# Moving the sign test to GpSimd and the eviction to ScalarE in the weight binarization of a sandwich layer

### Which function is being tuned?

```python
x = x + _layernorm(attn(_layernorm(x), W_Q, W_K, W_V, W_O, ...))
x = x + _layernorm(ffn(_layernorm(x), weight, bias))

def binarize_weight(w):                    # weight: 2048 x 2048
    alpha = jnp.mean(jnp.abs(w), axis=1, keepdims=True)
    bw = jnp.where(w >= 0, 1.0, -1.0) * alpha
    return jax.lax.stop_gradient(bw - w) + w
def ffn(x, weight, bias):
    return jnp.einsum('bsi,oi->bso', x, bw) + bias
```

### What was edited?

The sign test of each tile runs on GpSimd, behind the sum of absolute values; VectorE's write of the binarized rows waits for it and for the transposes of the tile before. The evictions of both banks run on ScalarE, and the waits of their readers are changed to ScalarE's counter. The place of the load in the program is the same: it is the first GpSimd instruction of each tile.

```diff
@@ emit_bw_tile(t)
         fw_t = p.op("gpsimd", lambda e, t=t, fpar=fpar: e.dma_start(
             fwst[fpar], fw_h.ap()[t * 128:(t + 1) * 128, :]),
             wait=wait, inc=FWs[fpar], incn=16)
...
-        p.drain("vector")
-        p.op("vector", lambda e, fpar=fpar: e.tensor_scalar(
-            fwst[fpar], fwst[fpar], 0.0, None, ALU.is_ge))
+        p.drain("gpsimd")
+        gp_ge = p.op("gpsimd", lambda e, fpar=fpar: e.tensor_scalar(
+            fwst[fpar], fwst[fpar], 0.0, None, ALU.is_ge),
+            wait=[("DV", dv_as)], inc="GP")
         p.drain("vector")
         dv_bw = p.op("vector", lambda e, fpar=fpar: e.tensor_scalar(
             v_sb[:], fwst[fpar], twoal[:, 0:1], negal[:, 0:1],
-            ALU.mult, ALU.add), inc="DV",
+            ALU.mult, ALU.add),
+            wait=[("GP", gp_ge), ("PE", pe_bw_last)], inc="DV",
...
-            wait = [("DV", dv_bw), ("DV", dv_bw_evac_half[half]),
+            wait = [("DV", dv_bw), ("SC", sc_bw_evac_half[half]),
...
-            dv_bw_evac_half[half] = p.op(
-                "vector", lambda e, t=t, b=b, c0=c0, c1=c1: e.tensor_copy(
+            p.drain("scalar")
+            sc_bw_evac_half[half] = p.op(
+                "scalar", lambda e, t=t, b=b, c0=c0, c1=c1: e.copy(
                     bwt3[:, c0:c1, t * 128:(t + 1) * 128],
...
-                wait=[("PE", pe_bw_last)], inc="DV")
+                wait=[("PE", pe_bw_last)], inc="SC")
@@ emit_back(i)
         if i == 0:
-            wait.append(("DV", B_DV))
+            wait += [("SC", B_SC), ("DV", B_DV), ("GP", B_GP)]
```

More of the change, by code:

```diff
@@ L305, in build_program @@
     dv_bw_evac_half = [0, 0]
+    sc_bw_evac_half = [0, 0]
     dv_bw_evac_last = 0
+    sc_bw_evac_last = 0
     dv_fw_free = {}
@@ L336, in emit_w_mms @@
                                  ("SC", sc_rinv_prev),
-                                 ("DV", max(dv_bw_evac_half)),
+                                 ("SC", max(sc_bw_evac_half)),
                                  ("DV", dv_qkv_evac_d.get((h, 0), dv_bank_free))]
@@ L395, in emit_bw_tile @@
     def emit_bw_tile(t):
-        nonlocal dv_bw_evac_last, pe_bw_last
+        nonlocal dv_bw_evac_last, sc_bw_evac_last, pe_bw_last
         fpar = t % 2
@@ L443, in emit_bw_tile @@
                                                       c=c1 - c0)),
-                wait=[("PE", pe_bw_last)], inc="DV")
-        dv_bw_evac_last = dv_bw_evac_half[(2 if NCH > 1 else 1) - 1]
+                wait=[("PE", pe_bw_last)], inc="SC")
+        sc_bw_evac_last = sc_bw_evac_half[(2 if NCH > 1 else 1) - 1]
     for h in range(H):
@@ L629, in build_program @@
                     wait += [("DV", dv_zevac.get(gidx - 1, 0)),
-                             ("DV", max(dv_bw_evac_half))]
+                             ("SC", max(sc_bw_evac_half))]
                 pe_av = p.op("tensor", lambda e, j=j, chunks=chunks: e.matmul(
```

### What did one profiled run look like?

The page is one execution under the profiler, slowest core; times in us unless marked ns, Lnnn a source line. Parts: engine busy times, 40 slices in busy tenths (PEclk is TensorE's granted clock), DMA queues, the critical chain, the costliest instruction groups (busy, mean ns, idle before and its releaser), DMA issues.

```text
span 2673.1 us, 27075 instructions; the slowest of 8 cores (2666.7 to 2673.1 us)
## 1 busy us (share of the span) xinstructions
PE 1926.3 (72%) x8336; PEld 824.3 (31%) x8336; DVE 991.2 (37%) x1760; ACT 555.0 (21%) x737; POOL 239.3 (9%) x558
## 2 busy tenths in 40 slices
PE   2458687786787877868878678686427877878874
PEld 1323232232332323323323233232223333333331
DVE  3532333323323333233332322334674435345343
ACT  1213213123032131230321303303001111111110
POOL 1001101111011010110101111101000000000000
PEclk9679798798898988989889789898658988988886
DMA  6322021120220211202104132322422122122110
GB/s 152 114 36 25 12 28 14 20 30 7 26 24 13 28 15 20 24 13 26 24 12 54 20 50 25 45 35 83 130 95 63 53 66 79 40 79 75 44 55 32
DMA packets 178473, 119.31 MB, mean 45 GB/s; under 512 B 168100, under 2 KB 168100, under 8 KB 170148
## 3 DMA queue, kind: packets, MB, share of 16 engines
q0 software_dynamic: 107200, 75.51, 16.3%
q1 hardware_dynamic: 71140, 42.07, 6.2%
HBM read 125.97 MB, written 25.17 MB: 57 GB/s over the span
## 4 chain that ended last, share of the span: by engine, by line
PE 53%; DVE 17%; ACT 10%; issue 9%; DVEq 5%; POOL 3%; DMA 2%; ACTq 1%; POOLq 0%
PE psA L356 8%; PE psB L356 8%; PE psE L631 7%; ACT ptil L563 5%; PE psC L818 5%; DVEq L58 5%; PE psC L356 4%; PE psC L595 3%; DVE st L210 3%; PE psD L818 2%; PE psE L818 2%; POOL ptil L585 2%; PE psD L356 2%; PE psE L356 2%; DMA c<-x 2%
## 5 line engine op out<-in xcount | busy, mean ns | idle before, releaser
L614 DVE TENSOR_TENSOR ptil<-ptil,c 128x512 bf16<-128x512 bf16 x640 | 220.2, 417 | 507.2 <-ACT c L604 507.2
L356 PE MATMUL psB<-arena_a,wbuf 128*128 128x512 bf16 x1024 | 304.1, 384 | 3.2 <-ACT arena_a L276 3.2
L356 PE MATMUL psA<-arena_a,wbuf 128*128 128x512 bf16 x1024 | 302.7, 382 | 4.6 <-ACT arena_a L276 3.1
L631 PE MATMUL psE<-ptil,v 128*128 128x512 bf16 x640 | 190.2, 393 | 51.2 <-DVE ptil L614 51.2
L595 PE MATMUL psC<-ptil,onem_sb 128*128 128x512 bf16 x640 | 186.6, 408 | 50.1 <-POOL ptil L582 24.1
L563 ACT ACTIVATE ptil<-psA,mbias 128x1024 bf16<-128x1024 f32 x160 | 178.3, 1114 | 207.5 <-PE psA L549 127.0
L818 PE MATMUL psC<-arena_a,c 128*128 128x512 bf16 x512 | 168.7, 414 | 57.5 <-DVE c L805 57.5
L585 POOL TENSOR_TENSOR ptil<-ptil,tri_sb 128x128 bf16<-128x128 bf16 x256 | 108.7, 425 | 1012.2 <-ACT ptil L563 1012.1
L563 ACT ACTIVATE ptil<-psB,mbias 128x1024 bf16<-128x1024 f32 x160 | 177.2, 1107 | 0.2 <-issue 0.2
L499 ACT ACTIVATE srow<-srow 1x1 f32<-1x1 f32 x16 | 3.2, 202 | 820.2 <-DVE srow L495 820.2
L549 PE MATMUL psA<-qt,kt 128*128 128x512 bf16 x320 | 112.6, 438 | 77.0 <-ACT ptil L563 49.6
(11 more groups left out here) (121 smaller groups left out, 2205.1 us busy)
## 6 DMA issues: line engine op xcount, KB each, us to landing
c<-fw POOLq DMA_DIRECT2D x16, 1024.0 KB, 5.2
ptil<-x SPq DMA_DIRECT2D x16, 1024.0 KB, 8.1
out<-wbuf POOLq DMA_DIRECT2D x16, 1024.0 KB, 5.3
wbuf<-wq POOLq DMA_DIRECT2D x16, 512.0 KB, 6.7
wbuf<-wk POOLq DMA_DIRECT2D x16, 512.0 KB, 6.6
c<-x SPq DMA_DIRECT2D x8, 1024.0 KB, 5.7
wbuf<-wv POOLq DMA_DIRECT2D x16, 512.0 KB, 6.6
zs<-c SPq DMA_DIRECT2D x64, 128.0 KB, 2.0
```

The source lines that it names most:

```text
L356: e.matmul(banks[bidx], wslot[sl][:, c * 128:(c + 1) * 128], ln1t3[:, c, s * SLW:(s + 1) * SLW], start=(c == 0), stop=(c == NCH - 1)),
L614: dv_norm[j] = p.op("vector", lambda e, j=j, g=g: e.tensor_tensor(pslot[j], pslot[j], rbc[g % 2], ALU.mult), wait=wait, inc="DV")
L631: pe_av = p.op("tensor", lambda e, j=j, chunks=chunks: e.matmul(psE[:, 0:GQ], v_sb[:, j * 128:(j + 1) * 128], pslot[j], start=(j == 0), st ...
```

### What were the times without the change?

| what | value |
|---|---|
| time, median of 3 runs | 2677.85 us (2676.57 to 2758.63) |
| profiled execution: time, and span of its slowest core | 2674.71 us, 2673.1 us |
| VectorE busy, whole span | 991.2 us (37%) |
| ScalarE busy, whole span | 555.0 us (21%) |
| GpSimd busy, whole span | 239.3 us (9%) |
| sign test L417, mean of 16 | 1227 ns |
| binarized rows L420, mean of 16 | 1346 ns |
| 1920 to 2001 us of the span: TensorE / VectorE / ScalarE / GpSimd busy | 19.59 / 61.71 / 0.00 / 4.23 us of 81 |
| granted TensorE clock, 1920 to 2001 us | 0.50 |

### Faster or slower?

The edit cost 2.9% of the run time.

The changed kernel takes 2755.21 us (median of 10 runs, 2749.64 to 2936.07); the kernel before takes 2676.32 us beside it (10 runs). The ratio is 1.0286, with a 95% interval of 1.0274 to 1.0298: slower. By the ratio the change costs 77 us, by these medians 75. The profiled execution took 2749.13 us with a span of 2747.6, which is 74.5 above the span before.

The account below looks back on a forecast made before the run. The loop over weight tiles, not TensorE, was taken to set the binarization's time. 15 steps add 29 us, the first tile 1.8 and the late projection copy 3, in all 34 us: 2711 us, range 2690 to 2742.

Parts of the forecast that it names:

- The loop: Loop over weight tiles: load waits behind the previous tile's sign test; step 7.8 us + X, 10.8 us, 29 more over 15.
- X: Time of one tile's sign test on GpSimd, 2048 columns: bounded at 2.2 to 6.8 us, estimated at 3.
- 5.2 us of load: In each loop step, the time for the next weight tile's load to land, 5.2 us, added after the sign test.
- 0.3 of hand-offs: In each loop step, hand-offs between sum, sign test and load, about 0.3 us.
- The rival of 2653 us: Weight-tile loads still run ahead: step 6.9 us, 30 less over 15, about 2653 us; no separate chance given.
- The late copy of the first projection by ScalarE: After all evictions, ScalarE copies row tile 0's projection out late and the next projection waits for banks: 3 us more.
- VectorE's stall of 10.4 us: VectorE's wait behind row tile 0's projection, 10.4 us, vanishes; already counted in the loop's sum.

### Why was the prediction wrong: the mechanism was right, the sign test was mis-sized?

The prediction was 2711 us with a range up to 2742, and the changed kernel took 2755 us, or 2751 by the median that is used here. The main cause of the slowdown is that the sign test, put between two loads in GpSimd's program, took away the prefetch of the weight tiles, and turned each of 16 tiles into a serial chain of sum, GpSimd sign test and load. The numbers that show it come from taking the change apart. With the evictions on ScalarE alone the kernel took 2651.8 us, 25 below the 2677 of before. With the sign test on GpSimd as well, but the loads running ahead of it (and GpSimd's drain ahead of the load), it took 2691.7: the slower sign test costs 40. With the loads behind the sign test, as the change has them, it took 2751: the lost prefetch costs 59. Together -25 + 40 + 59 = 74 us. The 2691.7 was measured in another set of runs, in which the kernel before took 2686 instead of 2677, so the border between 40 and 59 could be some microseconds off by times alone; the traces confirm it. There the 15 steps of the loop take 132.9 us before, 104.5 with the evictions moved alone, 141.9 with the sign test moved as well and the loads ahead of it, and 201.0 as changed: -28, +37 and +59. The split goes by this order of steps. The sign test and the load are in one chain, and a shorter sign test saves as much there too: halved, with the loads still behind it, it gave back 39 us.

- **The loop was foreseen, and held.** The prediction said that the load of tile t+1 would stand behind the sign test of tile t, that a step would be the sum of 2.27 us, the sign test X, 5.2 us of load and 0.3 of hand-offs, and that the evictions would not count. Measured steps are 2.29 + 5.36 + 5.2 + 0.2 = 13.0 us, against 8.3 in the steady tiles of before. With the sign test alone moved and the evictions left on VectorE the kernel took 2749 us, with the same step: in a steady tile VectorE still waited 0.77 us for the load.
- **The step that failed is X.** GpSimd's sign test was bounded at 2.2 to 6.8 us, from a memset at 1.1 ns per column and a two-input multiply at 3.3 ns, and then taken as 3 because the multiply, over 128 columns only, was thought to be mostly fixed cost. It measured 5.35: 2.5 ns per column, fixed cost 0.17 us. Two widths of the memset in the trace of before would have given a fixed part: 201 ns for 128 columns (the line below) and 418 for 384 leave 93. The multiply's 425 ns less these 93 are 332/128 = 2.6 ns per column, and so 5.3 + 0.1 us for the sign test. That so near a value comes out is in part luck: the multiply is bf16 with two inputs and has one width only, and no run shows that its fixed part is the memset's or why the one-input f32 test should run at its rate. Put into the prediction's own sum, 5.36 gives 15 x 13.16 - 133.0 + 4.1 + 3 = 71.5 and a time of 2749 us; the range that was given, 2690 to 2742, ended at about X = 5. Its own upper bound for X, 6.8, would have given 2772. With a sign test over half of the columns, 2.76 us, the kernel took 2711.6 us, about what the prediction gave for an X of 3.

```profile
L582 POOL MEMSET ptil<- 128x128 bf16 x64 | 12.9, 201 | 0.0
```

- By the Trainium skill, GPSIMD Engine Reference, Engine selection, GpSimd runs an elementwise operation with one input at roughly line rate. This trace does not agree for this one (f32, in place, compare with a constant): 5354 ns against 1227 on VectorE, over four times as long. The Trainium skill, GPSIMD Engine Reference, Performance versus the Vector engine, gives a two-input f32 add of 2048 columns 4497 ns; the one-input test here is slower than that.
- **A term was missing: the second load of the stage.** The sum took 5.2 us for each load. The load of tile 1 took 10.8. It now left at 1868 us, into SyncE's loads of x and of the attention output. Before, it left at 1850 and cost nothing. That these loads delay it is read from the times and was not tested by moving them. The trace of before had the warning: the load that left at 1865.45, into the same loads, took 10.4 us there, and only the median of 5.2 went into the sum. The term is 5.6 us of a miss of 41 in the span (74.5 against 34 forecast); most of the rest is the sign test, 2.36 us more in each of 16 tiles, or 38, less 2 in the hand-offs.
- **The other side.** The rival of 2653 us rested on the loads still running ahead, with a step of 6.9 us. They did not. Even with the loads ahead a step is 9.24 us, since X is 5.35, and the kernel is then at 2691.7, above the kernel before by 6 us beside it and by 15 against its first set of runs. With the loads of tiles 2 to 15 issued by SyncE instead it took 2690.4, 0.3% above. Of the arrangements tried, only the one with the sign test back on VectorE was faster than before, at 2651.8.
- **The end.** The late copy of the first projection by ScalarE was put at 3 us. From the last eviction on the span grew by 1.7; against the run with the evictions left on VectorE the part from the last sum on grew by 5.5, so the term had the right sign and its size is not settled. VectorE's stall of 10.4 us behind that projection is gone, as said: the sum of the next tile ran under it. It could not show in the total while each tile took 13.0 us.

What looked like a cure was not one at first. With only the load moved ahead of the sign test the kernel still took 2744 us, for a second reason that the changed kernel carries unseen: the drain that stands before the sign test waits until GpSimd's load in flight has landed. With the load still ahead of the sign test and only this drain moved, ahead of the load, the kernel took 2691.7 us. In the changed kernel the sum waits for the same load, so there the drain should cost nothing; no run took it out of the changed kernel.

### What carries over to other kernels?

A low busy share does not mean that an engine which issues loads has time to give: an instruction put into its program stands before every later load, and if it waits for data of the present tile, the prefetch is gone. Before counting what another engine is relieved of, write down the chain from one load to its use to the next load in the new program order. Take the rate of an operation on a new engine from the nearest rows after removing their fixed part, and let the range cover the whole span that those rows leave. Take the first load of a stage from its own row and not from the median of all. Here the 25 us gain was in the half of the change that moved work to an engine with no load to issue.

### What did the runs show of the hardware that was not expected?

- GpSimd's drain waits for the landing of the load that GpSimd issued before it. With the load at 1966.36 and the sum done at 1967.99, the next instruction started at 1971.78, and where the load took 8.6 us instead of 5.2 it started 8.9 us after the issue; with the drain ahead of the load, or the load issued by SyncE, it started 0.17 and 0.15 us behind the sum. GpSimd's compute did run while its own load was in flight, 1.8 us after the issue.
- A one-input f32 compare in place costs 2.5 ns per column on GpSimd (5354 ns for 2048 columns, 2760 for 1024), 0.17 us fixed, and 1227 ns for 2048 columns on VectorE.
- The same 1 MB load takes 5.0 to 5.3 us to land in the steady tiles. Issued just behind SyncE's loads of x (1 MB each) and of the attention output (0.5 MB each) it took 10.8, and 10.4 in the kernel before. That those loads are the reason was not tested.
